# Query and key columns laid out by kind: two 96x96 Gram products a pair, squares and sums for the norms on other engines

**Profiler page.** One profiled execution on the slowest core, in us unless ns is written; L12 is line 12 of the kernel. 1 busy time (PEld: TensorE's weight loads), 2 busy tenths in 40 slices (PEclk: granted clock), 3 DMA queues, 4 the chain that ended last, 5 costly groups with the idle time before them and its releaser, 6 DMA issues.

```text
span 2641.3 us, 45656 instructions
## 1 busy us (share of the span) xinstructions
PE 2375.5 (90%) x18588; PEld 2129.4 (81%) x18588; DVE 1316.1 (50%) x3221; ACT 834.5 (32%) x1298; POOL 183.5 (7%) x239
## 2 busy tenths in 40 slices
PE   3999999999999999999999992599999999982686
PEld 3999948957963499999999992599999999981454
DVE  4323354354345544444555558644444555557755
ACT  7823354255345530244001551500442000001442
POOL 2000000000000181000000005400000000000210
PEclk9999999999999999999999996799999999996898
DMA  6500000004000340000000006600000000019945
GB/s 118 85 10 1 1 0 1 1 1 96 1 1 8 88 73 1 1 1 1 1 1 1 1 1 200 159 12 1 1 1 1 1 1 1 1 31 272 314 136 143
DMA packets 79143, 117.29 MB, mean 44 GB/s; under 512 B 11216, under 2 KB 60592, under 8 KB 76048
## 3 DMA queue, kind: packets, MB, share of 16 engines
q1 hardware_dynamic: 71648, 110.76, 17.1%
q10 hardware_dynamic: 7184, 3.84, 0.6%
q0 software_dynamic: 128, 0.01, 0.0%
HBM read 64.25 MB, written 50.33 MB: 43 GB/s over the span
## 4 chain that ended last, share of the span: by engine, by line
PE 83%; DVE 9%; ACT 4%; issue 1%; SPq 1%; DMA 1%; POOL 0%; ACTq 0%; DVEq 0%; POOLq 0%
PE bank L1030 18%; PE bank L1031 17%; PE bank L1032 17%; PE bank L929 15%; PE bank L993 7%; PE bank L944 3%; PE bank L934 3%; DVE stats L1169 3%; ACT work L686 2%; PE bank L1144 1%; DVE image L1426 1%; PE bank L1116 1%; DVE band L1299 1%; DVE image L1389 1%; SPq L363 1%
## 5 line engine op out<-in xcount | busy, mean ns | idle before, releaser
L1375 DVE TENSOR_TENSOR image<-bank,image 112x128 f32<-112x128 f32 x2032 | 661.0, 325 | 711.6 <-PE bank L1032 711.6
L1030 PE MATMUL bank<-image,scan_wt 112*112 112x128 f32 x4064 | 810.4, 280 | 9.7 <-ACT image L783 6.7
L1031 PE MATMUL bank<-image,scan_wt 112*112 112x126 f32 x4064 | 771.5, 271 | 0.0
L1032 PE MATMUL bank<-image,scan_wt 112*112 112x126 f32 x4064 | 770.3, 270 | 0.0
L1031 PEld LDWEIGHTS bank<-image,scan_wt 112*112 112x112 f32 x4064 | 581.8, 176 | 0.0
L1030 PEld LDWEIGHTS bank<-image,scan_wt 112*112 112x112 f32 x4064 | 567.6, 175 | 15.9 <-ACT image L783 7.1
L1032 PEld LDWEIGHTS bank<-image,scan_wt 112*112 112x112 f32 x4064 | 579.2, 176 | 0.0
L686 ACT ACTIVATE work<-image,gn_shift,gn_scale 48x567 f32<-48x567 f32 (+5 forms) x384 | 334.7, 904 | 332.4 <-PE bank L934 220.3
L929 PE MATMUL bank<-work 112*128 112x192 f32 x2304 | 422.7, 332 | 10.5 <-issue 10.5
L929 PEld LDWEIGHTS bank<-work 112*128 112x128 f32 x2304 | 373.7, 192 | 12.9 <-issue 12.4
L779 ACT COPY work<-image 48x256 f32 x192 | 80.6, 420 | 685.3 <-PE bank L1032 684.9
(11 more groups left out here) (158 smaller groups left out, 1481.8 us busy)
## 6 DMA issues: line engine op xcount, KB each, us to landing
work<-saved SPq DMA_DIRECT2D x64, 384.0 KB, 9.0
image<-flat_rows SPq DMA_DIRECT2D x4, 3072.0 KB, 15.9
out<-image SPq DMA_DIRECT2D x8, 1536.0 KB, 8.4
flat_rows<-image SPq DMA_DIRECT2D x46, 192.0 KB, 6.2
saved<-image SPq DMA_DIRECT2D x20, 384.0 KB, 7.2
band<-in_x SPq DMA_DIRECT2D x16, 384.0 KB, 5.8
work<-in_x SPq DMA_DIRECT2D x16, 384.0 KB, 5.8
saved<-image SPq DMA_DIRECT2D x8, 768.0 KB, 8.1
```

The source lines that it names most:

```text
L1030: mm(dst, wt[:, 1], src, start=True, stop=False)
L1031: mm(dst[:, 1:J2, :], wt[:, 0], src[:, 0:J2 - 1, :], start=False, stop=False)
L1032: mm(dst[:, 0:J2 - 1, :], wt[:, 2], src[:, 1:J2, :], start=False, stop=True).then_inc(s_prod[g], 1)
L1375: v.tensor_tensor(line(g, along_w, at), prod, line(g, along_w, src), ALU.add).then_inc(s_state[g], 1)
```

**Starting point.**

| what | value |
|---|---|
| time, median of 3 runs | 2647.49 us (2646.57 to 2648.41) |
| span of the profiled execution | 2641.3 us |
| TensorE matmuls, busy | 2375.5 us, 90% |
| VectorE, busy | 1316.1 us, 50% |
| ScalarE, busy | 834.5 us, 32% |
| GpSimd, busy | 183.5 us, 7% |
| mean granted TensorE clock | 0.960 of full |
| Gram products, matmul busy | 108.1 us, 1024 instructions |

**Reference program.**

```python
def _l2_normalize(t):
    n = jnp.sqrt(jnp.sum(t * t, axis=-1, keepdims=True))
    return t / jnp.maximum(n, EPS)                    # EPS = 1e-12
qkv = conv1x1(x, qkv_w); qkv = depthwise3x3(qkv, dw_w)
q, k, v = jnp.split(qkv, 3, axis=1)                   # each (4, 48, 128*128)
q = _l2_normalize(q)
k = _l2_normalize(k)
attn = softmax(einsum('bhcn,bhdn->bhcd', q, k) * temperature, axis=-1)    # 48x48 an image
out = einsum('bhcd,bhdn->bhcn', attn, v)
return conv1x1(out, proj_w)
# the whole: x = x + layer(group_norm(x)) for attention, two directional scans, a gated MLP
```

**Modification.** The columns of a 192-column half pair go from (set, kind, channel) to (kind, set, channel): 96 query columns of two sets, then 96 key columns. One product, query columns against key columns, then takes the place of two: its two diagonal 48x48 blocks, one per set, hold what is wanted, and the other two blocks are not used. The diagonal no longer holds the norms. VectorE squares the evicted pair, GpSimd sums the squares over the 32 pairs in SBUF, and TensorE sums the result over partitions with a matrix of ones. TensorE also adds the two diagonal blocks with two products by parts of the identity. The norm steps move to other slots.

```diff
-        qk_w = [cut(at + i * 6 * QK, [3, 2, QK], P) for i in range(2)]
+        qk_w = [cut(at + i * 6 * QK, [3, 2 * QK], P) for i in range(2)]
+        qk_w_taps = [w.rearrange("p d (t s c) -> p d t s c", t=2, s=2) for w in qk_w]
...
+        square = [cut(at + i * 4 * QK, [4 * QK]) for i in range(2)]
+        at += 8 * QK
+        band_tail = band[:, :, :].rearrange("p a b -> p (a b)")[:, IN_COLS:]
+        norm_sum = [band_tail[:, i * 4 * QK:(i + 1) * 4 * QK] for i in range(2)]
...
# GpSimd
+            for b in range(NB):
+                for i in range(PAIRS):
+                    n = b * PAIRS + i
+                    pool.wait_ge(s_square, n + 1)
+                    if i == 0:
+                        if b >= 2:
+                            pool.wait_ge(s_sm_t, 3 * (b - 2) + 1)
+                        nc.gpsimd.tensor_copy(norm_sum[b % 2], square[i % 2]).then_inc(s_norm_sum, 1)
+                        continue
+                    pool.wait_ge(s_norm_sum, TWO + n)
+                    nc.gpsimd.tensor_tensor(norm_sum[b % 2], norm_sum[b % 2], square[i % 2], ALU.add)\
+                        .then_inc(s_norm_sum, 1)
...
# ScalarE
             def norms(b):
-                act.wait_ge(s_sm_v, 5 * b + 1)
-                nc.scalar.activation(col[:, 2:3], col[:, 1:2], ACT.Sqrt).then_inc(s_sm_a, 1)
+                act.wait_ge(s_sm_v, 5 * b + 2)
+                nc.scalar.activation(norms_sb, norms_sq, ACT.Sqrt).then_inc(s_sm_a, 1)
...
# TensorE, convolution: the packed products write both kinds of one set
-                            last = mm(dst[:, side * QK:(side + 1) * QK], blk_2[n % 2][:, side, sub, o:o + 2 * J2],
-                                      qk_w2[:, side, :], start=False, stop=(side == 1))
+                            last = mm(dst.rearrange("p (t s c) -> p t s c", t=2, s=2)[:, :, side, :],
+                                      blk_2[n % 2][:, side, sub, o:o + 2 * J2],
+                                      qk_w2[:, side, :].rearrange("p (t c) -> p t c", t=2),
+                                      start=False, stop=(side == 1))
...
# TensorE, Gram products
-                    for c in range(4):
-                        v = qk_sb[i % 2][:, c * QK:(c + 1) * QK]
-                        last = mm(bank_gram[0:QK, 0:QK], v, v, start=(i == 0 and c == 0),
-                                  stop=(i == PAIRS - 1 and c == 3))
+                    for c in range(2):
+                        v = qk_sb[i % 2][:, c * 2 * QK:(c + 1) * 2 * QK]
+                        last = mm(bank_gram[0:QK, 0:QK], v[:, 0:QK], v[:, QK:2 * QK], start=(i == 0 and c == 0),
+                                  stop=(i == PAIRS - 1 and c == 1))
...
-            def key_norms(b):
-
-                own_wait(pe, s_sm_v, 5 * b + 2)
-                mm(bank_small[0:C, 0:C], ones, gram_d[:, C:QK], start=True, stop=True).then_inc(s_sm_t, 1)
+            def norm_sums(b):
+
+                pe.wait_ge(s_sm_v, 5 * b + 1)
+                pe.wait_ge(s_norm_sum, TWO + (b + 1) * PAIRS)
+                sums = norm_sum[b % 2].rearrange("p (c t s k) -> p c t s k", c=2, t=2, s=2)
+                for n, (c, s) in enumerate(itertools.product(range(2), range(2))):
+                    mm(bank_small[0:C, 0:C], ones, sums[:, c, 1, s, :], start=(n == 0), stop=(n == 3))
+                for n, (c, s) in enumerate(itertools.product(range(2), range(2))):
+                    mm(bank_small[0:C, C:C + 1], sums[:, c, 0, s, :], ones[:, 0:1], start=(n == 0), stop=(n == 3))
+                for s in range(2):
+                    last = mm(bank_small[0:C, 128:128 + C], ident[0:QK, s * C:(s + 1) * C],
+                              gram[:, s * C:(s + 1) * C], start=(s == 0), stop=(s == 1))
+                last.then_inc(s_sm_t, 1)
...
-                           {SLOTS[2] - 1: lambda: key_norms(b), SLOTS[4] - 1: lambda: mixing(b),
+                           {SLOTS[1] - 1: lambda: norm_sums(b), SLOTS[4] - 1: lambda: mixing(b),
...
-                        {(2, 0): lambda: key_norms(NB - 1), (5, 0): lambda: mixing(NB - 1),
+                        {(1, 0): lambda: norm_sums(NB - 1), (5, 0): lambda: mixing(NB - 1),
...
# VectorE, behind each eviction
                 v.tensor_copy(qk_sb[i % 2], bank[i % 2][:, 0:4 * QK]).then_inc(s_qk_sb, 1)
+                dve.wait_ge(s_norm_sum, pairs + (i + 1))
+                dve.wait_ge(s_qk_sb, pairs + (i + 1 + TWO))
+                v.tensor_tensor(square[i % 2], qk_sb[i % 2], qk_sb[i % 2], ALU.mult).then_inc(s_square, 1)
...
# VectorE, softmax steps 0 to 2
                 if t == 0:
                     dve.wait_ge(s_gram, b * PAIRS + (PAIRS + TWO))
-                    link(v.tensor_copy(gram, bank_gram[0:QK, 0:QK]))
-                    link(v.tensor_tensor(gram_d, gram, ident[0:QK, 0:QK], ALU.mult))
-                    link(v.tensor_reduce(col[:, 0:1], gram_d, AX, ALU.add))
-                    v.tensor_scalar(col[:, 1:2], col[:, 0:1], NORM_FLOOR_SQ, None, ALU.max).then_inc(s_sm_v, 1)
+                    v.tensor_copy(gram, bank_gram[0:QK, 0:QK]).then_inc(s_sm_v, 1)
                 elif t == 1:
+                    dve.wait_ge(s_sm_t, 3 * b + 1)
+                    v.tensor_copy(logits, bank_small[0:C, 128:128 + C])
+                    v.tensor_scalar(norms_sq, bank_small[0:C, 0:C + 1], NORM_FLOOR_SQ, None, ALU.max).then_inc(s_sm_v, 1)
+                elif t == 2:
                     dve.wait_ge(s_sm_a, 2 * b + 1)
-                    link(v.reciprocal(col[:, 3:4], col[:, 2:3]))
-                    v.tensor_scalar(gram_d, ident[0:QK, 0:QK], col[:, 3:4], None, ALU.mult).then_inc(s_sm_v, 1)
-                elif t == 2:
-                    dve.wait_ge(s_sm_t, 3 * b + 1)
-                    link(v.scalar_tensor_tensor(out=logits, in0=gram[0:C, C:QK], scalar=col[0:C, 3:4],
-                                                in1=bank_small[0:C, 0:C], op0=ALU.mult, op1=ALU.mult))
+                    link(v.reciprocal(norms_sb, norms_sb))
+                    link(v.scalar_tensor_tensor(out=logits, in0=logits, scalar=norms_sb[:, C:C + 1],
+                                                in1=norms_sb[:, 0:C], op0=ALU.mult, op1=ALU.mult))
...
-                for t in {0: (0,), 1: (1,), 2: (2,), 4: (3,), 5: (4,), 7: (5,)}.get(n, ()):
+                for t in {0: (0,), 1: (1,), 3: (2,), 4: (3,), 5: (4,), 7: (5,)}.get(n, ()):
```

More of the change, by code:

```diff
@@ L9 @@
+import itertools
 from contextlib import ExitStack
@@ L74 @@
 KEPT = 5
-WORK = 13488
+WORK = 13904
 SLICE = 6
@@ L175, in build @@
         gram = cut(at, [QK], QK)
-        gram_d = cut(at + QK, [QK], QK)
-        at += 2 * QK
+        norms_sq, norms_sb = cut(at + QK, [C + 1], C), cut(at + QK + C + 1, [C + 1], C)
+        at += 2 * QK + 2
         v_sb, proj_sb, logits, probs, probs_n, mix_t = (cut(at + i * C, [C], C) for i in range(6))
-        ones = cut(at + 6 * C, [C], QK)
+        ones = cut(at + 6 * C, [C])
         at += 7 * C
@@ L254, in build @@
         s_gram = sem("s_gram")
+        s_square = sem("s_square")
+        s_norm_sum = sem("s_norm_sum")
         s_sm_v = sem("s_sm_v")
@@ L535, in ms @@
                 pool_chain.link(nc.gpsimd.memset(v, value))
-            for s, n in ((s_split, FOUR), (s_qk_sb, TWO), (s_gram, TWO), (s_x1, TWO),
+            for s, n in ((s_split, FOUR), (s_qk_sb, TWO), (s_gram, TWO), (s_norm_sum, TWO), (s_x1, TWO),
                          (s_conv, 2 * NBLK), (s_qk, 4), (s_swap, 1), (s_add, FOUR)):
@@ L739, in attention @@
                         stage(b, n, n % 2)
-                        if n in (2, 4):
-                            (norms if n == 2 else exponentials)(b + 1)
+                        if n in (3, 5):
+                            (norms if n == 3 else exponentials)(b + 1)
                     return
@@ L929, in conv_pair @@
                             last = mm(dst, (blk_z, blk_n)[buf][n % 2][:, o:o + 2 * J2],
-                                      qk_w[buf][:, dy].rearrange("p a b -> p (a b)"),
+                                      qk_w[buf][:, dy],
                                       start=(t == 0), stop=(packed is None and t == len(prods) - 1))
@@ L1227, in _ @@
                 for dy in range(3):
-                    v.tensor_tensor(qk_w[buf][rows, dy, pos, :], qkv_sb[rows, 0:QK], dw_sb[rows, dy * 3 + dx, 0:QK],
-                                    ALU.mult)
+                    v.tensor_tensor(qk_w_taps[buf][rows, dy, :, pos, :],
+                                    qkv_sb[rows, 0:QK].rearrange("p (t c) -> p t c", t=2),
+                                    dw_sb[rows, dy * 3 + dx, 0:QK].rearrange("p (t c) -> p t c", t=2), ALU.mult)
             for side, dx in ((0, 0), (1, 2)):
```

**Outcome.** New time over old: 0.9843, so faster.

| kernel | median | range |
|---|---|---|
| before | 2647.95 us | 2646.57 to 2649.97 (4 runs) |
| after | 2608.66 us | 2604.49 to 2609.48 (4 runs) |

The ratio is 0.9843, with a 95% interval of 0.9828 to 0.9858: 39.3 us less, 2612 forecast. The profiled execution, the fastest of the four, took 2604.49 us, with a span of 2602.7 us (2641.3 before) and a mean granted TensorE clock of 0.959 (0.960 before).

What follows compares the result with a forecast made beforehand. TensorE was taken to bound the query and key stage: 2647.5 - 43.5 (Gram) + 2 (not reaching the end) + 7 (norm products) = 2613 us, set at 2612 us for possibly cheaper small instructions, range 2602 to 2622.

Steps and rivals of the forecast that it cites:

- The main cause: Query and key stage: TensorE sets the pace, busy all 110.00 us, so halving the Gram instructions comes wholly off the path.
- The size of the gain: Gram products, query and key stage: 0.68 / 2 = 0.34 us less a pair, 43.5 us over 128 pairs.
- The parts that do not reach the end: Last Gram product's eviction wait at stage ends, and two first-stage pairs beside the second group norm: 2 us not gained.
- The norm products: Added on TensorE's path: 20 small instructions in place of two, 1.7 us a batch, 7 us in all.
- a delay that the sum had put at nothing: Query and key stage: VectorE's eviction, square and half the packing, and GpSimd's sum, fit in a pair of about 3.8 us.
- Squares and sums off the path: VectorE's square about 0.5 us, some 64 us in all, and GpSimd's sum near 1.1 us, both off the path.
- The rival: VectorE and GpSimd slow each other on memory; TensorE's slots missed by 0.8 us a pair, near 2710 us; slower: chance 0.03.

**Why the prediction was right.**

**The main cause, as forecast.** The query and key stage is TensorE work back to back, so the Gram instructions taken out came off the total. With two of the four Gram products a pair put back, the rest of the change kept, the kernel took 2649.65 us, as long as before the change (2649.28 us beside it); with them out it takes 2608.66 us. The forecast was 2612 us for the whole.

**The size of the gain.** I took 0.34 us off each of 128 pairs, 43.5 us. The chain of waits shows four instructions in 0.34 us where eight took 0.68 us. Putting the products back cost 41.0 us, where 43.5 us less the 2 us that I held not to reach the end is 41.5 us.

**The parts that do not reach the end.** I took off 2 us. At the turn to an output convolution the last product waits for its own eviction, and 0.35 us was saved there in place of 0.68 us. There are three such turns, 1.0 us. The last two Gram groups of the first image run while TensorE has to wait for blocks behind the second group norm anyway: it stood idle behind them for 3.80 us before and 4.14 us after, so their 0.68 us saved nothing. Together that is 1.7 us.

**The norm products were mis-sized.** I put 20 instructions at 2 us an image, from products with 112 weight columns that took 1.90 us for 18. With 48 weight columns they took 1.03 us, in place of 0.21 us for the key norm product. That is 0.8 us an image and 3.2 us in all, where I had 7 us: the largest error of the sum, 3.8 us too much. Against it stands a delay that the sum had put at nothing, 0.6 us an image in the three images with packing beside sums, under 2 us in all (see below). That the total came within 3.3 us of 2608.66 us is in part because these two errors have opposite signs, and a difference of this size is no larger than the scatter of the runs (2604.49 to 2609.48 us).

**Squares and sums off the path.** The square took 558 ns (forecast 0.5 us), the sum 1.00 us alone and 1.50 us behind a VectorE copy (forecast 1.1 us). With 31 of 32 squares and sums left out the kernel took 2605.12 us, at the same ratio to before as the change, 0.984. So they cost little, though VectorE and GpSimd do hinder one another: by the stages of the traces 0.6 us an image, too little for the medians to show.

**The rival was a true mechanism, and nearer than I had put it.** I had written that the two engines on one memory might slow each other until evictions and packing miss TensorE's slots, by 0.8 us a pair. They did slow each other: the first 512-column copy of each packing, 112 in all, went from 47.2 to 78.8 us. No eviction was slowed. Most of that was absorbed, since TensorE needs a packing only at the next block, and some 0.6 us an image came through, as a gap of 0.36 us ahead of one block and a slower group behind it. With every GpSimd sum done twice, the slack was gone in some blocks: 2627.39 us, 18.7 us more, with TensorE standing up to 1.98 us ahead of a block. The busy shares hardly show it: VectorE's share of the span was 54% with one sum a pair and 56% with two.

**What to carry to other kernels.**

Where one engine's instructions follow each other without a gap, count the instructions that go and multiply by their spacing in the chain of waits, not by their recorded duration (85 ns against 248 ns here). A product that computes twice what is wanted can be the cheaper one: two 96x96 products with half their blocks unused beat four 48x48 products with none by 36.9 us here. Work moved to GpSimd is free only until it meets VectorE's SBUF copies often enough; look at how many of them a GpSimd instruction can hit ahead of the next thing that TensorE waits for.

**What the runs showed of the hardware.**

- A small product's time does not stand in its own row alone. Eight instructions of 48x48 took 0.49 us in the chain, and the group of 128 weight columns behind them 0.17 us more than elsewhere (1.50 against 1.33 us). The cause stays open; the weight loads show short gaps around such groups, but no run here tells what they wait for.
- A VectorE copy from SBUF to SBUF and a GpSimd sum hold each other up, in whichever order they come: 0.42 us became 1.13 us, 1.00 us became 1.50 us. VectorE's evictions from PSUM were not touched: with two sums a pair, ten began beside a sum and took 557 to 559 ns. The squares kept to 557 to 561 ns in the changed kernel, but there none ran beside a sum; with two sums a pair, five began while a sum ran and took 561 to 1080 ns.
- A short operation is as exposed as a large copy: the scaling of a 48x48 tile, 240 ns before the change, took 1012 to 1019 ns beside a sum, in three of the four images.
